# One deformable convolution and a sorted mixture of experts: VectorE instead of ScalarE copies the first layers' weights for the last 32 tiles

## The chip, the cores and the metric

One core of a Trainium2 chip runs the whole program. The metric is the device time of one execution in microseconds (us), as the median of several runs. A trace of one further execution comes from the hardware profiler.

## What is computed

The input x is 4 images of 64 x 64 pixels with 256 channels, in float32.

```python
x = x + dcnv2(layernorm(x))        # deformable 3x3 convolution, 256 -> 256 channels
t = layernorm(x)                   # 16384 tokens of 256 channels
p = softmax(t @ router_w.T)        # 8 experts, the best two are taken, weights normed to sum 1
x = x + t + sum over the two: weight * (gelu(t @ w1[e] + b1[e]) @ w2[e] + b2[e])
```

The deformable convolution reads, for each pixel and each of 9 taps, 4 corners at a computed place, weighs them, and multiplies the sum with the kernel.

## The kernel before

**Slots.** Every engine has its own program, and all are written along one counter of slots, 0 to 645 (`for slot in range(END)`). Nothing but semaphores ties the engines together, so one engine may be in slot 604 while another is in 605. Slots 0 to 575 (`SLOTS`) each hold one unit of the convolution: two gathers by GpSimd, a first corner by ScalarE, six multiply-adds by VectorE, transposes and matmuls by TensorE. Its last matmuls are in slot 578.

**Groups.** The tokens are sorted by expert in 9 groups. GpSimd scatters the rows of a group into a sorted buffer in memory (`usort`). The sorted rows are worked in 164 tiles of 2 x 128 rows; each half of a tile belongs to one expert. Results go to `ysort`, from where GpSimd gathers them back (`yg`, L484), two gathers for each block of 128 tokens, and VectorE adds them up.

**Tiles.** Tile `i` has a slot `TILE_SLOT[i]`, written down by a formula. Its steps stand at fixed distances from it:

- distance 0: TensorE turns the rows (`xin`, L991). TensorE and ScalarE each read two expert numbers of the tile from SBUF into registers (`value_load` of `tid`, L984 and L584). ScalarE then copies the two experts' first-layer weights out of `experts` into `wcur` (L586), two copies of 128 x 512;
- distance 1: ScalarE copies the turned rows out of PSUM (L574);
- distance 2: TensorE's first layer from `wcur` (16 matmuls, L1014); ScalarE copies two columns (`picked`, L561);
- distance 3: ScalarE's GELU, four instructions (L568);
- distance 4: TensorE's second layer (two bias matmuls L970, eight matmuls L973, which read `experts` directly); ScalarE copies the result out (L596), and SyncE stores it in `ysort`.

`wcur` has two buffers (`NW`), so the copy for tile `i` waits until the first layer of tile `i - 2` is done:

```python
at(act, l1, i - NW + 1)
place[i] = [act.value_load(...) for n in (2 * j, 2 * j + 1)]
```

TensorE's first layer waits for `w1_done`. Within a slot TensorE does the second layer, the turn, then the first layer. ScalarE does `picked`, GELU, the copy of turned rows, the register loads, the weight copy, `acc` (L591, which starts the sum of a block of tokens), and the result copy. `picked` waits for the second layer that TensorE does in the same slot.

**The tiles behind the convolution.** `FIRST_LATE` is the first tile whose slot is above 585. It is tile 132, in slot 586. Tiles 132 to 163 are the late ones: 32 tiles in slots 586 to 626. Up to slot 602 they stand two or three slots apart, from 602 on there is one in every slot.

**The combination.** Block `n` of 128 tokens is summed in slot `COMB_SLOT[n]`. ScalarE sets `acc` one slot ahead of it, GpSimd gathers in that slot, and VectorE adds twice (L810). The gather of block `n` waits for the sum of block `n - 3` (3 buffers of `yg`). Behind the convolution these slots are 609 to 640, one block in each. VectorE also sorts the last group there, in slots 591 to 595.

Of the kernel before, what the change touches and what calls it, by code (L numbers as in the profile page):

```python
# [10 lines left out]
NE = 8  # L11
# [39 lines left out]
NXIN, NACC, NYG, NW = 3, 4, 3, 2  # L51
NG = 3
W2_AT, B1_AT, ROW_AT, BLKW = KC * C, 2 * KC * C, 2 * KC * C + KC, 2 * KC * C + KC + 1
# [38 lines left out]
TILE_AT = {x: i for i, x in enumerate(TILE_SLOT)}  # L92
COMB_AT = {c: n for n, c in enumerate(COMB_SLOT)}
SCATTER_AT = {c: [n for n, d in enumerate(SCATTER_SLOT) if d == c] for c in SCATTER_SLOT}
FIRST_TILE = [sum(tiles(h) for h in range(g)) for g in range(len(GROUPS) + 1)]
NT = FIRST_TILE[-1]
GROUP_OF_TILE = [g for g in range(len(GROUPS)) for _ in range(tiles(g))]
# [30 lines left out]

FIRST_LATE = next(i for i, x in enumerate(TILE_SLOT) if x > SLOTS + LAG + 6)


# [37 lines left out]
def metaformer_kernel(nc, x, wc, bias_rows, low_c, pick_c, ones_c, upper_c, woff, offbias, rwt, wblk, ident_c, grid_c, above_c, shift_c,  # L171
# [3 lines left out]
    ALU, ACT = mybir.AluOpType, mybir.ActivationFunctionType  # L175
# [14 lines left out]
    with ctx:  # L190
# [3 lines left out]
        def sem(name):  # L194
            return ctx.enter_context(nc.semaphore(name))

        wc_sb = sb("wc_sb", [P, TAPS * KC * C])
        experts = sb("experts", [P, KC * (H + 2) * W])
        blocks = experts[:, 0:NE * BLKW]
        wcur = sb("wcur", [P, NW, 2, W2_AT])  # L200
# [22 lines left out]
        tef, tid = sb("tef", [P, 2 * MAX_TILES]), sb("tid", [P, NG, 2 * MAX_TILES], i32)  # L223
# [21 lines left out]
        def place_in(n):  # L245
# [18 lines left out]
        s_ident, s_first, s_const, s_wc, s_blocks = (sem(n) for n in ("s_ident", "s_first", "s_const", "s_wc", "s_blocks"))  # L264
# [18 lines left out]
        tanh_done, tw_done, sorting, counted, n_done, n_read, scanned, placed, pos_done = (  # L283
            sem(n) for n in ("tanh_done", "tw_done", "sorting", "counted", "n_done", "n_read", "scanned", "placed", "pos_done"))
        scattered = [sem(f"scattered{r}") for r in range(UR)]
        x_in = [sem(f"x_in{r}") for r in range(NXIN)]
        y_out = [sem(f"y_out{r}") for r in range(2)]
        w1_done, pick_done, x_tr, x_copied, l1, gelu, l2, y_done = (sem(n) for n in ("w1_done", "pick_done", "x_tr", "x_copied", "l1", "gelu", "l2", "y_done"))
        acc_set, out_done = sem("acc_set"), [sem(f"out_done{r}") for r in range(NACC)]
        y_in, comb = [sem(f"y_in{r}") for r in range(NYG)], sem("comb")  # L290

        def at(eng, s, value):

            if value > 0:
                eng.wait_ge(s, value)
# [193 lines left out]
        def _(act):  # L489
# [42 lines left out]
            place = {}  # L532
            for slot in range(END):
                i, part = a_step_at(slot)
# [27 lines left out]
                if (i := TILE_AT.get(slot - GELU)) is not None:  # L562
                    act.wait_ge(l1, i + 1)
                    at(act, l2, i - 1)
                    for h, first in enumerate(place.pop(i)):
                        for m in range(KC):
                            n = m * TILE + h * ROWS
# [7 lines left out]
                if (i := TILE_AT.get(slot - X_TURN)) is not None:  # L575
                    gi = GROUP_OF_TILE[i]
                    j = i - FIRST_TILE[gi]
                    if i == 0:
                        act.wait_ge(s_blocks, 16)
                        act.wait_ge(a_math, MATH * 2 * BATCH)  # L580
                    if j == 0:
                        act.wait_ge(pos_done, gi + 1)
                    at(act, l1, i - NW + 1)
                    place[i] = [act.value_load(tid[0:1, gi % NG, n:n + 1], min_val=0, max_val=(NE - 1) * BLKW) for n in (2 * j, 2 * j + 1)]  # L584
                    for h, first in enumerate(place[i]):
                        act.activation(wcur[:, i % NW, h, 0:W2_AT], experts[:, bass.ds(first, W2_AT)], ACT.Copy).then_inc(w1_done, 1)  # L586
                if (n := COMB_AT.get(slot + 1)) is not None:
                    s, t = divmod(n, BT)
                    act.wait_ge(kept, 2 * (s + 1))
# [18 lines left out]
        def _(dve):  # L608
# [190 lines left out]

            dve.wait_ge(s_const, 16 * 7)  # L800
            for slot in range(END):
                if (n := COMB_AT.get(slot)) is not None:
                    gi = GROUP_OF_SUPER[n // BT]
                    t = n - BT * GROUPS[gi][0]
                    dve.wait_ge(acc_set, n + 1)
                    dve.wait_ge(y_in[n % NYG], 32 * (n // NYG + 1))
                    for kk in range(2):
                        if kk:
                            dve.wait_ge(comb, 2 * n + 1)
                        dve.scalar_tensor_tensor(out=acc[:, n % NACC, :], in0=yg[:, n % NYG, kk, :], scalar=tw[:, gi % NG, t, kk:kk + 1],  # L810
                                                 in1=acc[:, n % NACC, :], op0=ALU.mult, op1=ALU.add).then_inc(comb, 1)
                if (s := super_at(slot, NORM)) is not None:
                    dve.wait_ge(rstd_done, s + 1)
                    dve.tensor_copy(mean[:, s % KEPT, :], mv[:, :, 0]).then_inc(kept, 1)
                    dve.tensor_tensor(std[:], veps[:], rstd[:], ALU.mult).then_inc(s_std, 1)
                    for t in range(BT):
                        dve.tensor_scalar(u[s % UR][:, t, :], u[s % UR][:, t, :], mv[:, t, 0:1], rstd[:, t:t + 1],
                                          ALU.subtract, ALU.mult).then_inc(u_done, 1)
                    dve.wait_ge(s_std, s + 1)
                    dve.tensor_scalar(std1[:, s % KEPT, :], std[:], 1.0, None, ALU.add).then_inc(kept, 1)  # L820
                if (s := super_at(slot, TOP)) is not None:
                    top_two(s)
                if (gi := group_at(slot, HOT)) is not None:
                    sort_hot(gi)
                if (gi := group_at(slot, TW)) is not None:
                    dve.wait_ge(tanh_done, gi + 1)
                    if gi >= NG:
                        dve.wait_ge(comb, 2 * BT * GROUPS[gi - NG][1])
                    for kk in range(2):
                        dve.tensor_scalar(tw[:, gi % NG, 0:tokens(gi), kk], tnh[:, 0:tokens(gi)], 0.5 - kk, 0.5, ALU.mult, ALU.add).then_inc(tw_done, 1)  # L830
                    dve.wait_ge(tw_done, 2 * (gi + 1))
                if (gi := group_at(slot, STARTS)) is not None:
                    sort_starts(gi)
                if (gi := group_at(slot, POS)) is not None:
                    sort_positions(gi)
                if slot < SLOTS:
                    s, p = divmod(slot, PAIRS)
                    dve.wait_ge(first_corner, 2 * slot + 2)
                    for q in range(1, CORNERS):
                        for t in range(2):  # L840
                            v = 2 * p + t
                            if q > 1:
                                dve.wait_ge(stt, 6 * slot + 2 * (q - 2) + t + 1)
                            sum_ = dst = bil[slot % BILS][:, t, :]
                            if slot >= IN_BANKS:
                                sum_ = psum[:, sum_bank(slot), t * C:(t + 1) * C]
                                dst = sum_ if q < CORNERS - 1 else dst
                            dve.scalar_tensor_tensor(out=dst, in0=ring[(2 * slot + t) % RING][:, q * C:(q + 1) * C],  # L848
                                                     scalar=plan_st[:, v // HU, q, v % HU:v % HU + 1], in1=sum_,
                                                     op0=ALU.mult, op1=ALU.add).then_inc(stt, 1)  # L850
                for h, step in enumerate((SUM0, SUM1)):
                    if (s := super_at(slot, step)) is not None:
                        add_residual(s, h)
                i, part = a_step_at(slot)
                if i is not None:
                    stage_one(i, part)

        @block.tensor
        def _(pe):
# [73 lines left out]
            for slot in range(END):  # L933
# [28 lines left out]
                if (i := TILE_AT.get(slot - L2)) is not None:  # L962
# [5 lines left out]
                    for h, first in enumerate(expert.pop(i)):  # L968
                        dst = psum[:, bank(i, 6), h * C:(h + 1) * C]
                        pe.matmul(dst, picked[:, i % NW, h, :].to_broadcast([P, P]), biases[:, 0, :], start=True, stop=False, skip_group_check=True)  # L970
                        for k in range(KC):
                            n = k * TILE + h * ROWS
# [3 lines left out]
                if (i := TILE_AT.get(slot - X_TURN)) is not None:  # L976
                    gi = GROUP_OF_TILE[i]
# [24 lines left out]
                    ins.then_inc(tr, 1)  # L1002
                if (i := TILE_AT.get(slot - L1)) is not None:
                    pe.wait_ge(x_copied, i + 1)
                    pe.wait_ge(w1_done, 2 * (i + 1))
                    at(pe, gelu, 2 * KC * (same_banks_before(i) + 1))
                    if i <= FIRST_LATE:
                        at(pe, y_done, i)
                    for h in range(2):
                        for m in range(KC):  # L1010
                            n = m * TILE + h * ROWS
                            for k in range(KC):
                                rows = xt[:, i % 2, k * TILE:(k + 1) * TILE].rearrange("p (a h q) -> p h a q", a=2, h=2)[:, h]
                                ins = pe.matmul(psum[:, bank(i, 5), n:n + ROWS].rearrange("p (a q) -> p a q", a=2),  # L1014
                                                wcur[:, i % NW, h, k * C + m * P:k * C + (m + 1) * P], rows, start=k == 0, stop=k == KC - 1)
                    ins.then_inc(l1, 1)
# [77 lines left out]
```

## Time and profile before

| | us |
|---|---|
| median of 3 runs | 2550.43 (2546.56 to 2552.70) |
| the profiled execution's own time | 2552.25 |
| span of its trace | 2550.4 |
| TensorE busy | 2316.8 (91%) |
| VectorE busy | 1885.0 (74%) |
| GpSimd busy | 1711.1 (67%) |
| ScalarE busy | 1576.1 (62%) |
| weight copies L586, 328 of them | 189.0 |

The span is the time from the first to the last instruction of the program in the trace; the profiled execution took 1.85 us more than that. Busy shares are means over the whole span, and the stretch behind the convolution (about the last 200 us) looks different from the rest. Between 2425 and 2512 us ScalarE is busy for 69.8 of 87 us, VectorE for 17.5 and GpSimd for 36.8. TensorE's granted clock is 1.00 in that stretch.

### The profile page before, as it was taken

The numbers are of one execution on the slowest core, as the hardware profiler recorded it, in microseconds if no ns is written. First come the engines' busy times: TensorE is split into PE (matmuls) and PEld (weight loads), VectorE is DVE, ScalarE is ACT, GpSimd is POOL, SyncE is SP. The second block draws the span as 40 slices with busy tenths as digits, with TensorE's granted clock in tenths as the row PEclk, the third lists the DMA queues.
The fourth block names the chain that finished last, engine by engine and source line by source line (L and its number), as shares of the span: only waits on it lengthen the run. The fifth ranks groups of instructions, "written<-read, shape, count | busy, mean of one in ns | idle before, by whom it ended". The sixth has DMA issues, their size and how long they took to land.

```text
span 2550.4 us, 48440 instructions
## 1 busy us (share of the span) xinstructions
PE 2316.8 (91%) x14358; PEld 2067.1 (81%) x14358; DVE 1885.0 (74%) x5488; ACT 1576.1 (62%) x3808; POOL 1711.1 (67%) x1735
## 2 busy tenths in 40 slices
PE   7798998968999999999999998999999997898895
PEld 6788987857898888888888987888888886787784
DVE  4788898867787789778877888778967896675012
ACT  4554654535666666667666776666666765576675
POOL 1665655777557777777777777777777777655345
PEclk9899999989999999999999999999999999999998
DMA  9999999989999999999999999999999998996465
GB/s 316 369 396 393 389 405 351 324 321 360 335 328 349 376 383 358 349 360 398 363 349 347 392 371 351 352 380 367 341 359 365 383 364 297 357 338 188 144 196 170
DMA packets 369422, 869.58 MB, mean 341 GB/s; under 512 B 49160, under 2 KB 178440, under 8 KB 368912
## 3 DMA queue, kind: packets, MB, share of 16 engines
q0 software_dynamic: 190464, 671.20, 70.8%
q1 hardware_dynamic: 177440, 193.70, 22.2%
q8 instruction: 124, 2.03, 0.3%
q10 hardware_dynamic: 1264, 1.59, 0.2%
q14 instruction: 130, 1.06, 0.1%
HBM read 724.43 MB, written 141.90 MB: 340 GB/s over the span
## 4 chain that ended last, share of the span: by engine, by line
PE 28%; DMA 23%; DVE 17%; POOL 14%; issue 9%; ACT 7%; ACTq 2%; SPq 1%; POOLq 0%; DVEq 0%
DMA arena<-corner_table,plan_st 14%; PE psum L929 11%; POOL arena L453 10%; DVE arena L848 5%; DMA xin<-usort 5%; PE psum L1014 5%; PE psum L973 5%; DVE psum L848 4%; PE psum L1001 3%; POOL usort L470 3%; ACT tile_buf L568 2%; DMA yg<-ysort,pos 2%; ACTq L584 1%; POOL yg L484 1%; PE psum L991 1%
## 5 line engine op out<-in xcount | busy, mean ns | idle before, releaser
L453 POOL DMA_INDIRECT arena<-corner_table,plan_st x1152 | 1134.2, 985 | 503.9 <-issue 244.8
L929 PE MATMUL psum<-wc_sb,bt 128*128 128x256 f32 x4608 | 1109.0, 384 | 28.4 <-ACT bt L557 28.3
L848 DVE SCALAR_TENSOR_TENSOR psum<-arena,plan_st,psum 128x256 f32<-128x256 f32 x1788 | 742.3, 483 | 305.0 <-ACT psum L552 302.9
L929 PEld LDWEIGHTS psum<-wc_sb,bt 128*128 128x128 f32 x4608 | 848.9, 192 | 128.9 <-ACT bt L557 30.5
L552 ACT ACTIVATE psum<-arena,plan_st 128x256 f32<-128x256 f32 x894 | 401.4, 475 | 244.5 <-DMA arena<-corner_table,plan_st 207.3
L557 ACT ACTIVATE bt<-psum 128x512 f32<-128x512 f32 x576 | 338.6, 588 | 185.2 <-PE psum L1001 183.3
L1001 PE MATMUL psum<-ident,arena 128*128 128x128 f32 x2304 | 354.4, 277 | 86.1 <-DVE arena L848 42.1
L1001 PEld LDWEIGHTS psum<-ident,arena 128*128 128x128 f32 x2304 | 284.0, 143 | 170.3 <-DVE arena L848 65.2
L848 DVE SCALAR_TENSOR_TENSOR arena<-arena,plan_st,psum 128x256 f32<-128x256 f32 x894 | 386.7, 473 | 0.0
L848 DVE SCALAR_TENSOR_TENSOR arena<-arena,plan_st 128x256 f32<-128x256 f32 x774 | 316.8, 477 | 88.3 <-ACT arena L552 87.8
L484 POOL DMA_INDIRECT yg<-ysort,pos x256 | 248.9, 972 | 148.8 <-issue 79.3
L973 PE MATMUL psum<-experts,tile_buf 128*128 x1312 | 333.0, 381 | 0.0
L1014 PE MATMUL psum<-tile_buf,wcur 128*128 128x128 f32 x2624 | 325.3, 278 | 2.8 <-ACT tile_buf L596 2.8
L470 POOL DMA_INDIRECT usort<-arena,pos x256 | 258.4, 1010 | 99.9 <-issue 77.6
L1014 PEld LDWEIGHTS psum<-tile_buf,wcur 128*128 128x128 f32 x2624 | 311.7, 195 | 4.3 <-issue 4.0
L568 ACT ACTIVATE tile_buf<-psum,experts 128x128 f32<-128x128 f32 x656 | 188.1, 377 | 124.3 <-PE psum L1014 124.1
L810 DVE SCALAR_TENSOR_TENSOR acc<-yg,tw,acc 128x256 f32<-128x256 f32 x256 | 123.7, 484 | 185.8 <-ACT acc L591 149.6
L552 ACT ACTIVATE arena<-arena,plan_st 128x256 f32<-128x256 f32 x258 | 127.0, 505 | 193.4 <-DMA arena<-corner_table,plan_st 190.0
L973 PEld LDWEIGHTS psum<-experts,tile_buf 128*128 128x128 f32 x1312 | 227.5, 191 | 22.8
L586 ACT ACTIVATE wcur<-experts 128x512 f32 x328 | 189.0, 625 | 80.6 <-issue 79.9
L970 PE MATMUL psum<-biases,picked 128*128 128x256 f32 x328 | 139.2, 424 | 21.0 <-ACT tile_buf L568 20.5
L991 PE MATMUL psum<-ident,xin 128*128 128x128 f32 x656 | 101.0, 277 | 21.2 <-DMA xin<-usort 18.0
(107 smaller groups left out, 1877.2 us busy)
## 6 DMA issues: line engine op xcount, KB each, us to landing
xin<-usort SPq DMA_DIRECT2D x164, 256.0 KB, 6.7
ysort<-tile_buf SPq DMA_DIRECT2D x164, 256.0 KB
arena<-in_x SPq DMA_DIRECT2D x64, 512.0 KB, 12.4
corner_table<-arena SPq DMA_DIRECT2D x128, 256.0 KB, 7.8
arena<-corner_table,plan_st POOLq DMA_INDIRECT x1152, 7.1
out<-acc SPq DMA_DIRECT2D x128, 128.0 KB
usort<-xin SPq DMA_DIRECT2D x40, 256.0 KB
experts<-in_wblk SPq DMA_DIRECT2D x1, 4108.0 KB, 16.4
```

What stands on the lines that cost most here:

```text
L453: pool.indirect_dma_start(ring[r], None, tables[s // BLOCKS], bass.IndirectOffsetOnAxis(ap=plan_st[:, v // HU, CORNERS, v % HU:v % HU + 1] ...
L470: pool.indirect_dma_start(usort[SORT_IN[gi]], bass.IndirectOffsetOnAxis(ap=pos[:, gi % NG, col + kk:col + kk + 1], axis=0), u[s % UR][:, t ...
L484: pool.indirect_dma_start(yg[:, n % NYG, kk, :], None, ysort[gi % NG], bass.IndirectOffsetOnAxis(ap=pos[:, gi % NG, col + kk:col + kk + 1] ...
L552: act.activation(dst, ring[r][:, 0:C], ACT.Copy, scale=plan_st[:, v // HU, 0, v % HU:v % HU + 1]).then_inc(first_corner, 1)
L557: act.activation(bt[:, q % 2, :], psum[:, turn_bank(q), :], ACT.Copy).then_inc(bt_done, 1)
L568: act.activation(hid[:, i % 2, n:n + ROWS].rearrange("p (q a) -> p a q", a=2), psum[:, bank(i, 5), n:n + ROWS].rearrange("p (a q) -> p a q ...
L586: act.activation(wcur[:, i % NW, h, 0:W2_AT], experts[:, bass.ds(first, W2_AT)], ACT.Copy).then_inc(w1_done, 1)
L848: dve.scalar_tensor_tensor(out=dst, in0=ring[(2 * slot + t) % RING][:, q * C:(q + 1) * C], scalar=plan_st[:, v // HU, q, v % HU:v % HU + 1 ...
L929: ins = pe.matmul(psum[:, h, t * C:(t + 1) * C], bt[:, q % 2, n:n + P], wc_sb[:, w:w + C], start=False, stop=k9 == TAPS - 1 and k == KC - ...
L973: ins = pe.matmul(dst, hid[:, i % 2, n:n + P], experts[:, bass.ds(first + W2_AT + k * C, C)], start=False, stop=k == KC - 1, skip_group_ch ...
L1001: ins = pe.transpose(psum[:, turn_bank(q), n:n + P], bil[q % BILS][:, t, k * P:(k + 1) * P], ident[:])
L1014: ins = pe.matmul(psum[:, bank(i, 5), n:n + ROWS].rearrange("p (a q) -> p a q", a=2), wcur[:, i % NW, h, k * C + m * P:k * C + (m + 1) * P ...
```

## The change

For the late tiles (`i >= FIRST_LATE`) the two weight copies leave ScalarE's program and stand in VectorE's, one slot later (`W1_LATE = 1`), at the head of VectorE's slot. VectorE reads the two expert numbers into registers of its own. ScalarE goes on reading them too, since `picked` and the GELU's bias need them, but it no longer waits for `l1` ahead of that. A new semaphore `w1_late` counts VectorE's copies, and TensorE's first layer of a late tile waits for it. For tiles 0 to 131 the copies stay on ScalarE; there the wait for `l1` now stands behind the register loads.

```diff
+W1_LATE = 1
 FIRST_LATE = next(i for i, x in enumerate(TILE_SLOT) if x > SLOTS + LAG + 6)
...
@@ scalar
-                    at(act, l1, i - NW + 1)
                     place[i] = [act.value_load(tid[0:1, gi % NG, n:n + 1], min_val=0, max_val=(NE - 1) * BLKW) for n in (2 * j, 2 * j + 1)]
-                    for h, first in enumerate(place[i]):
-                        act.activation(wcur[:, i % NW, h, 0:W2_AT], experts[:, bass.ds(first, W2_AT)], ACT.Copy).then_inc(w1_done, 1)
+                    if i < FIRST_LATE:
+                        at(act, l1, i - NW + 1)
+                        for h, first in enumerate(place[i]):
+                            act.activation(wcur[:, i % NW, h, 0:W2_AT], experts[:, bass.ds(first, W2_AT)], ACT.Copy).then_inc(w1_done, 1)
@@ vector
             for slot in range(END):
+                if (i := TILE_AT.get(slot - W1_LATE)) is not None and i >= FIRST_LATE:
+                    gi = GROUP_OF_TILE[i]
+                    j = i - FIRST_TILE[gi]
+                    if i == FIRST_LATE:
+                        dve.wait_ge(s_blocks, 16)
+                    if j == 0 or i == FIRST_LATE:
+                        dve.wait_ge(pos_done, gi + 1)
+                    at(dve, l1, i - NW + 1)
+                    for h, n in enumerate((2 * j, 2 * j + 1)):
+                        first = dve.value_load(tid[0:1, gi % NG, n:n + 1], min_val=0, max_val=(NE - 1) * BLKW)
+                        dve.tensor_copy(wcur[:, i % NW, h, 0:W2_AT], experts[:, bass.ds(first, W2_AT)]).then_inc(w1_late, 1)
                 if (n := COMB_AT.get(slot)) is not None:
@@ tensor
-                    pe.wait_ge(w1_done, 2 * (i + 1))
+                    if i < FIRST_LATE:
+                        pe.wait_ge(w1_done, 2 * (i + 1))
+                    else:
+                        pe.wait_ge(w1_late, 2 * (i - FIRST_LATE + 1))
```

## Rows read from the trace of the kernel before

**Rows 1.** The chain that ended last, 2400 to 2480 us, shares by line
```profile
by line: issue 19.4%; ACT tile_buf L568 16.3%; ACTq L584 15.4%; PE psum L1014 9.0%; PE psum L973 8.7%; ACT wcur L586 6.8%; ACT tile_buf L596 6.1%; ACT tile_buf L574 3.8%; ACT picked L561 3.8%; PE psum L991 2.5%; ACTq L568 2.4%; PE psum L970
```
**Rows 2.** Windows, slots 606 to 609 and 609 to 627: start and end, length, busy
```profile
2410.29:2423.07 12.78, 12.78 (x90) 11.88 (x90) 0.00 (x0) 9.63 (x30) 1.96 (x2) 1.00 0.36 113
2423.07:2509.75 86.68, 81.13 (x544) 70.71 (x542) 17.45 (x36) 68.74 (x199) 36.89 (x39) 1.00 0.63 191
```
**Rows 3.** Timeline of TensorE: start, length, instruction, idle before it and releaser
```profile
2406.46 1.95 PE L1014 MATMUL psum<-tile_buf,wcur 128*128 128x128 f32 x16
2410.29 0.38 PE L970 MATMUL psum<-biases,picked 128*128 128x256 f32 x1 [1.88 <-ACT tile_buf L568]
...
2423.07 0.38 PE L970 MATMUL psum<-biases,picked 128*128 128x256 f32 x1
...
2490.51 0.39 PE L970 MATMUL psum<-biases,picked 128*128 128x256 f32 x1 [0.57 <-ACT tile_buf L568]
...
2495.01 0.36 PE L970 MATMUL psum<-biases,picked 128*128 128x256 f32 x1
...
2509.75 0.39 PE L970 MATMUL psum<-biases,picked 128*128 128x256 f32 x1 [0.73 <-ACT tile_buf L568]
```
**Rows 4.** Timeline of ScalarE, one slot from weight copy to weight copy
```profile
2448.41 1.15 ACT L586 ACTIVATE wcur<-experts 128x512 f32 x2 [1.33 <-issue]
2449.46 0.58 ACT L591 ACTIVATE acc<-arena,mean,std 128x256 f32<-128x256 f32 x1
2449.95 0.57 ACT L596 ACTIVATE tile_buf<-psum 128x512 f32<-128x512 f32 x1
2450.43 0.28 ACT L561 ACTIVATE picked<-experts 128x1 fp32r x2
2450.62 1.13 ACT L568 ACTIVATE tile_buf<-psum,experts 128x128 f32<-128x128 f32 x4
2451.61 0.61 ACT L574 ACTIVATE tile_buf<-psum 128x512 f32<-128x512 f32 x1
2453.43 1.15 ACT L586 ACTIVATE wcur<-experts 128x512 f32 x2 [1.20 <-issue]
```
**Rows 5.** Timeline of ScalarE, slots 604 and 605
```profile
2407.39 1.15 ACT L586 ACTIVATE wcur<-experts 128x512 f32 x2 [2.55 <-issue]
...
2409.10 1.14 ACT L568 ACTIVATE tile_buf<-psum,experts 128x128 f32<-128x128 f32 x4
```
**Rows 6.** ScalarE's register loads L584, 2400 to 2515 us: duration ns min/median/max
```profile
L584 ACTq TENSOR_LOAD <-tid x48: 272/422/724, 2400.9 to 2509.6; - x48
L584 ACTq FUSED_REGOPS  x48: 152/152/152, 2401.5 to 2510.2; - x48
```
**Rows 7.** Groups of VectorE by shape, whole span: busy, mean ns, idle before
```profile
L721 DVE TENSOR_TENSOR arena<-psum,arena 128x512 f32<-128x512 f32 x64 | 43.7, 682 | 2.3 <-DMA arena<-in_x 2.3
...
L734 DVE COPY logit<-psum 128x32 f32<-128x32 f32 x32 | 5.9, 186 | 23.0 <-PE psum L949 22.9
...
L643 DVE CAST wcur<-wcur 128x288 f32<-128x288 int32 x8 | 2.5, 310 | 0.3
```
**Rows 8.** Timeline of VectorE, the sum of one block of tokens
```profile
2450.08 1.01 DVE L810 SCALAR_TENSOR_TENSOR acc<-yg,tw,acc 128x256 f32<-128x256 f32 x2 [4.15 <-ACT acc L591]
```
**Rows 9.** Timeline of GpSimd, behind the convolution
```profile
2446.20 0.95 POOL L484 DMA_INDIRECT yg<-ysort,pos  x1 [2.12 <-DVE acc L810]
2447.46 0.96 POOL L484 DMA_INDIRECT yg<-ysort,pos  x1 [0.30 <-issue]
...
2519.74 0.95 POOL L484 DMA_INDIRECT yg<-ysort,pos  x1 [1.07 <-DVE acc L810]
```
**Rows 10.** Timeline of VectorE in the convolution, at 408 us
```profile
408.14 0.31 DVE L643 CAST wcur<-wcur 128x288 f32<-128x288 int32 x1
```
**Rows 11.** Timeline of GpSimd, the same moment
```profile
408.21 1.12 POOL L453 DMA_INDIRECT arena<-corner_table,plan_st  x1
```
**Rows 12.** GpSimd's scatters L470, whole span: duration ns min/median/max
```profile
L470 POOL DMA_INDIRECT usort<-arena,pos x256: 965/993/2582, 455.1 to 2408.1; - x128
```

More of the change, by code:

```diff
@@ L287, in metaformer_kernel @@
         y_out = [sem(f"y_out{r}") for r in range(2)]
-        w1_done, pick_done, x_tr, x_copied, l1, gelu, l2, y_done = (sem(n) for n in ("w1_done", "pick_done", "x_tr", "x_copied", "l1", "gelu", "l2", "y_done"))
+        w1_done, w1_late, pick_done, x_tr, x_copied, l1, gelu, l2, y_done = (sem(n) for n in ("w1_done", "w1_late", "pick_done", "x_tr", "x_copied", "l1", "gelu", "l2", "y_done"))
         acc_set, out_done = sem("acc_set"), [sem(f"out_done{r}") for r in range(NACC)]
```

## The prediction

> **What bounds the kernel now.** The change only touches tiles 132 to 163, behind the convolution, so the share of busy time over the whole span (TensorE 91%) says nothing here; I read that stretch alone. First the chain of waits for 2400 to 2480 us [rows 1]. The reader is to see that it does not run along one engine. ScalarE's lines (L568, L596, L586, L574, L561), its register loads (ACTq L584, 15.4%) and its issue time hold most of it, and TensorE's L1014 and L973 the rest. The weight copy itself has 6.8%.
>
> Next the windows, cut at the starts of TensorE's second layer in slots 606, 609 and 627 [rows 2]. In slots 606 to 608, before ScalarE has `acc` to do, TensorE is busy for all of 12.78 us: three cycles of 4.26 us with no idle time. In the 18 slots from 609 to 626 the stretch takes 86.68 us, 4.816 us for each slot, and TensorE is idle for 5.55 us of it. Here ScalarE is the slower one. The timeline of TensorE [rows 3] names ScalarE's GELU (L568) as what ends such idle time: 0.57 us in one slot, 0.73 in another, none in the slot that starts at 2495.01.
>
> ScalarE's own slot [rows 4] goes without a stop from one weight copy to the next, 2448.41 to 2453.43, which is 5.02 us. From start to start it is 1.05 us for two weight copies, 0.49 for `acc`, 0.48 for the result, 0.19 for `picked`, 0.99 for the GELU, and 1.82 from the copy of turned rows to the next weight copy, of which 1.20 us are the idle time in front of the weight copy. That idle time is the register loads: one load takes 0.42 us in the middle, 0.27 to 0.72, and 0.15 for the operation behind it, twice [rows 6].
>
> **What the change removes.** ScalarE loses the two copies of each late tile, 1.05 us a slot [rows 4]. It keeps the register loads and their gap. Its average slot falls from 4.816 to about 3.77 us, and the slot of rows 4 from 5.02 to 3.97. Both are below TensorE's 4.26. So from slot 609 on TensorE should set the pace. The gain is not the 1.05 us that ScalarE loses, but what lies between ScalarE's pace and TensorE's.
>
> Would ScalarE still hold up TensorE in another way? `picked` waits for the second layer that TensorE does in the same slot, and the GELU stands behind it. From `picked` to the end of the GELU is 2450.43 to 2451.75 [rows 4], 1.32 us. Meanwhile TensorE does the turn and a first layer, and that layer alone is 1.95 us [rows 3]. The GELU is in time by at least 0.6 us, less some 0.1 to 0.3 us from an end to the waiting start. And ScalarE's 3.97 us leave 0.3 us free until the next second layer ends. So both loops close below 4.26 us, if narrowly.
>
> TensorE's cycle without waits is the first term. Bounds: 4.26 us, the mean of three cycles [rows 2], and 4.50 us, the cycle from 2490.51 to 2495.01 [rows 3], which ended with no wait for ScalarE. A second way to bound it is to take away only the idle time that TensorE had, 5.55 us in all [rows 2]; that gives 81.13 / 18 = 4.51 us, the same. I take the mean over these four cycles, (12.78 + 4.50) / 4 = 4.32 us. Steady slots: 18 x (4.816 - 4.32) = **8.9 us**; ends 5.6 and 18 x (4.816 - 4.26) = 10.0 us.
>
> A second term is a single stall. At 2410.29 TensorE had waited 1.88 us for the GELU of tile 139 [rows 3]. That tile's first layer was over before the next one started at 2406.46 [rows 3]. But ScalarE stood at the weight copy of tile 141, 2.55 us idle and then 1.15 us busy [rows 5], because that copy waits for the same first layer to give back its buffer. Only then came the GELU, at 2409.10 [rows 5]. With copy and wait gone, ScalarE reaches that GELU before its input is ready, and it runs beside the first layer of tile 140. The second layer starts when that one is done, 1.88 us earlier: **1.9 us**, ends 0 (if ScalarE's loads are late for another reason) and 1.9.
>
> Before slot 602 tiles stand two or three slots apart and TensorE waits for the GELU of the tile it just fed; ScalarE then has the copies behind it and idle time around them, so their removal costs and gives nothing but tenths of a us, which I leave out. Tiles 0 to 131 keep their copies. The `l1` wait that moved behind the register loads there was for a tile done slots before, so nothing.
>
> **What it adds.** VectorE gets 64 copies of 128 x 512 and 64 register loads. The trace has no such copy. Nearest rows: a single-source instruction takes 0.186 us for 32 elements and 0.310 for 288 [rows 7], 0.48 ns for each further element, so 0.310 + 224 x 0.00048 = 0.42 us for 512. Bounds: 0.31 us and the 0.68 us of a two-source instruction of 512 elements [rows 7]. I take 0.42, as the cast is the nearest in kind. The loads on VectorE I price by ScalarE's [rows 6], 0.42 + 0.15. A slot on VectorE: 2 x (0.57 + 0.42) + 1.01 for the sum of a block [rows 8] = 2.99 us; with both upper bounds 2 x (0.87 + 0.68) + 1.01 = 4.11 us. Either is under 4.26, and VectorE is idle for 4.15 us ahead of that sum now [rows 8]. In slots 587 to 608 it has no sum at all, and only the last group's sort.
>
> Is the copy in time? It waits for the first layer of tile `i - 2`, and its own first layer comes two slots later. Between are two cycles less one first layer, 2 x 4.32 - 1.95 = 6.7 us. The copy's half of the slot is 1.98 us, at most 3.10, and a sum may be in front of it, 1.01 us. That leaves over 2.5 us. Behind the copy in VectorE's queue are the sum of the same slot and, in slots 591 to 595, steps of the last sort. The sum comes up to 2 us later than its `acc`. SyncE's store and GpSimd's gather for the third block on wait for it. That gather has three slots, 13 us, and two gathers take 2 x 1.26 = 2.5 us [rows 9]. So no wait appears. The moved step issues no transfer, so SyncE's and GpSimd's queues are not passed by anything.
>
> VectorE and GpSimd run side by side in that stretch, and the new copies are single-source instructions within SBUF. At 408 us such an instruction lay beside a gather [rows 10], and the gather took 1.12 us in place of 0.95 [rows 9, 11]. Two such gathers make 2.9 us a slot, still below 4.3: nothing. The Trainium skill (SBUF — State Buffer, sections "SBUF: two separate sides" and "A bandwidth-pool intuition that's wrong") has a rule that speaks against the change: a VectorE instruction in a 2-port mode, which a float32 copy within SBUF is, holds a port pair alone, and GpSimd cannot write descriptors meanwhile; its example is a transfer of about 620 ns that takes about 3100 ns. By that figure, an estimate, a slot's two gathers would take 5 us longer and GpSimd would be the bound. The row at 408 us agrees that there is a loss but makes it 0.17 us.
>
> **The end.** From the gather at 2519.74 on, GpSimd's gathers run back to back [rows 9]. That gather waited 1.07 us for a sum, which hangs on ScalarE's `acc` in slot 628, so the whole run moves with the tiles. Before it GpSimd has idle time, 2.12 us in a slot [rows 9]. 18 slots shorter by 0.5 us use up 0.5 of that. So the gain reaches the end in full.
>
> **Sum.** 8.9 + 1.9 = 10.8 us from the profiled execution's 2552.25 gives 2541.5. That execution lies 1.8 us above the median of the runs shown, 2550.43, and the gain does not depend on this: 2550.43 - 10.8 = **2539.6 us**, 0.42% faster.
>
> **The rivals.**
>
> Rival 1, TensorE is the bound almost as much as ScalarE. TensorE reads the same registers and issues its queue behind waits, and its gaps ahead of the turn stay. For: 4.50 us in the one late cycle, and only 5.55 us idle in 86.68 [rows 2, 3]. Against: 4.26 three times in a row, with the same loads. If the cycle stays at 4.6 us and the stall at 2410 halves, the gain is 18 x 0.2 + 0.9 = 4.5 us: 2545.9.
>
> Rival 2, a new wait for VectorE's weights or for registers. With three engines reading the numbers, each load could go to its upper end, 0.72 us in place of 0.42 [rows 6]. ScalarE's slot would be 3.97 + 0.6 = 4.57 us and bind again: 18 x (4.816 - 4.57) + 1.9 = 6.3 us at best; with VectorE's copy late by 0.3 us in every slot as well, 0.9 us, no change, 2549.5.
>
> Rival 3, slower: gathers held up by VectorE's copies. It decides once two gathers take more than 4.82 us, each 2.41 with the 0.30 of issue in place of 1.26 [rows 9]. For: GpSimd's instructions do reach 2.58 us at times [rows 12]. Against: the row at 408 us. At 2.58 + 0.30 each, a slot is 5.76 us: 18 x (5.76 - 4.816) = 17 us more, less the 1.9: 2565.5. The port rule of the Trainium skill (SBUF — State Buffer, section "SBUF: two separate sides") describes this case; the trace has so far shown only its mild form.
>
> **How the numbers follow.** Chances: forecast 0.65, rival 1 0.17, rival 2 0.12, rival 3 0.06. The measurement tells about 0.2% from no change, 5.1 us. The forecast's own range: gain 5.6 to 11.9 us, 2538.5 to 2544.8; runs of one kernel spread by a few us, so I widen it downwards to 2535.5. Taking in rival 1 and the upper part of rival 2, 2535.5 to 2547.5 leaves out the rest of rival 2, rival 3 and a little. Faster by over 0.2%: nearly the whole forecast, a third of rival 1 and of rival 2, 0.72. Within: 0.21. Slower: rival 3 and a mishap of the others, 0.07.
>
> **What the profile after would show.** Right: the windows of slots 609 to 626 near 77.8 us with TensorE idle for under 1 us; idle time on ScalarE ahead of `picked`, released by TensorE's L973; no wait of L1014 for VectorE; copies of about 0.42 us on VectorE; the 1.88 us at 2410 gone; L484 still 0.95 to 1.1 us; the last 16 sums shifted as a block. Wrong: TensorE's second layer still released by L568 in most slots (rival 2), the turn behind gaps by issue at 4.5 us a slot (rival 1), or L484 over 2 us and sums waiting for yg (rival 3).

## The result and the profile after

The kernel after takes 2535.29 us (median of 16 runs, 2527.15 to 2542.42), the kernel before beside it 2548.32 us (16 runs, 2542.49 to 2556.38). The ratio is 0.9937 (95% interval 0.9928 to 0.9947), which on 2548.3 us is 16.1 us less, 13.5 to 18.4. The medians differ by 13.0 us and the two profiled spans by 13.8 (2550.4 to 2536.6). The forecast was 10.8 us less: the direction held, the size was too small, and the median fell 0.2 us outside the range.

Much of the difference between two executions comes from the convolution, which the change hardly touches: in the twelve traces whose convolution has all copies on ScalarE, the second layer of tile 132 (slot 590) starts anywhere between 2358.6 and 2369.7 us. So I also give, for each trace, the time from that start to the end of the span. It is 183.7 us before and 169.1 after, 14.6 us less.

First the windows of the kernel after, cut at the same two places as [rows 2], the starts of the second layer in slots 606, 609 and 627. Columns: start and end, length, then busy time of TensorE, its weight loads, VectorE, ScalarE and GpSimd, and the granted clock, DMA share and GB/s.

```profile
2408.53:2421.10 12.57, 12.57 (x93) 11.79 (x92) 2.90 (x7) 6.82 (x23) 4.38 (x5) 1.00 0.47 150
2421.10:2496.57 75.47, 75.47 (x543) 70.67 (x542) 33.01 (x72) 54.28 (x163) 36.29 (x38) 1.00 0.73 215
```

The 18 slots take 75.47 us in place of 86.68, 11.2 us less, and 4.193 us each. TensorE has no idle time left in them. The granted clock is 1.00, the upper of its two levels, before and after.

TensorE's timeline after, to be held against [rows 3]:

```profile
2401.93 0.39 PE L983 MATMUL psum<-biases,picked 128*128 128x256 f32 x1 [0.91 <-ACT tile_buf L569]
...
2408.53 0.36 PE L983 MATMUL psum<-biases,picked 128*128 128x256 f32 x1
...
2496.57 0.36 PE L983 MATMUL psum<-biases,picked 128*128 128x256 f32 x1
```

The second layer of slot 606 starts with no wait, where it had 1.88 us. From the second layer before it (2401.64 before, 2401.93 after) to this one are 8.65 us before and 6.60 after: 2.05 us less.

ScalarE's timeline after, one slot:

```profile
2448.61 0.32 ACT L562 ACTIVATE picked<-experts 128x1 fp32r x2 [1.12 <-PE psum L986]
2448.90 1.16 ACT L569 ACTIVATE tile_buf<-psum,experts 128x128 f32<-128x128 f32 x4
2449.92 0.61 ACT L575 ACTIVATE tile_buf<-psum 128x512 f32<-128x512 f32 x1
2450.83 0.60 ACT L593 ACTIVATE acc<-arena,mean,std 128x256 f32<-128x256 f32 x1 [0.29 <-issue]
2451.33 0.58 ACT L598 ACTIVATE tile_buf<-psum 128x512 f32<-128x512 f32 x1
2452.80 0.31 ACT L562 ACTIVATE picked<-experts 128x1 fp32r x2 [0.89 <-PE psum L986]
```

Two things changed against [rows 4]. The copies are gone, and ScalarE now waits for TensorE ahead of `picked`. But the gap of the register loads, 1.20 us in rows 4, is down to 0.29 us as well. I had kept that gap in ScalarE's slot. It is the clue that the rest of this document follows up.

VectorE and GpSimd after, timelines of one slot and of the start of the last run of gathers:

```profile
2447.26 1.16 DVE L814 COPY wcur<-experts 128x512 f32 x2 [2.10 <-PE psum L1030]
2448.34 1.00 DVE L823 SCALAR_TENSOR_TENSOR acc<-yg,tw,acc 128x256 f32<-128x256 f32 x2
```
```profile
2506.26 0.95 POOL L485 DMA_INDIRECT yg<-ysort,pos  x1 [1.06 <-DVE acc L823]
```

The two copies and the sum of a block follow each other, with 2.10 us of waiting for TensorE's first layer in front. The last run of gathers starts 13.5 us earlier than in [rows 9], behind the same kind of wait: the gain reaches the end as one block.

### The profile page after: what moved, and what is told of

Same layout as the page of the kernel before. It is cut to its first block, busy times and chain, and to the rows that moved or that the text cites. A ratio compares the mean times of both kernels' runs of the same rounds, so it can differ in the third digit from the quotient of the medians.

```text
span 2536.6 us, 48627 instructions
## 1 busy us (share of the span) xinstructions
PE 2315.0 (91%) x14358; PEld 2073.4 (82%) x14358; DVE 1913.8 (75%) x5552; ACT 1548.6 (61%) x3744; POOL 1718.9 (68%) x1735
## 4 chain that ended last, share of the span: by engine, by line
PE 35%; DMA 23%; DVE 15%; POOL 12%; issue 7%; ACT 5%; ACTq 1%; SPq 1%; POOLq 0%; DVEq 0%
DMA arena<-corner_table,plan_st 15%; PE psum L942 12%; POOL arena L454 8%; PE psum L1030 7%; PE psum L986 6%; DVE psum L861 5%; DMA xin<-usort 5%; DVE arena L861 5%; PE psum L1014 3%; POOL usort L471 2%; DMA yg<-ysort,pos 2%; PE psum L1004 2%; POOL yg L485 1%; DMA plan_st<-plans 1%; PE psum L911 1%
## 5 line engine op out<-in xcount | busy, mean ns | idle before, releaser
L1014 PE MATMUL psum<-ident,arena 128*128 128x128 f32 x2304 | 355.4, 278 | 90.5 <-DVE arena L861 45.0
L1014 PEld LDWEIGHTS psum<-ident,arena 128*128 128x128 f32 x2304 | 285.6, 143 | 173.0 <-DVE arena L861 66.8
L588 ACT ACTIVATE wcur<-experts 128x512 f32 x264 | 152.1, 624 | 53.5 <-issue 53.0
L983 PE MATMUL psum<-biases,picked 128*128 128x256 f32 x328 | 138.6, 422 | 13.5 <-ACT tile_buf L569 13.4
L598 ACT ACTIVATE tile_buf<-psum 128x512 f32<-128x512 f32 x164 | 96.3, 587 | 46.5 <-PE psum L986 46.3
```

The lines of the kernel that those rows point to most:

```text
L1014: ins = pe.transpose(psum[:, turn_bank(q), n:n + P], bil[q % BILS][:, t, k * P:(k + 1) * P], ident[:])
```

## The experiments

Eleven more kernels ran, each beside the kernel before. "Cycle" is TensorE's time for a slot, from the second layer of slot 610 to that of 627, divided by 17; in the dense versions it is the same stretch counted back from the last tile. The diffs below show the lines that matter; where a count of a wait has to follow, that line is left out.

| kernel | median us | ratio (95% interval) | cycle us | idle ahead of slot 606 us | tile 132 to the end us |
|---|---|---|---|---|---|
| before | 2548.32 | | 4.810 | 1.88 | 183.7 |
| after | 2535.29 | 0.9937 (0.9928 to 0.9947) | 4.192 | 0 | 169.1 |
| order only | 2537.17 | 0.9943 (0.9929 to 0.9958) | 4.214 | 0.81 | 171.3 |
| VectorE from slot 607 | 2535.62 | 0.9941 (0.9926 to 0.9957) | 4.197 | 0.81 | 170.5 |
| VectorE up to slot 606 | 2536.54 | 0.9938 (0.9922 to 0.9953) | 4.226 | 0 | 169.6 |
| nobody copies | 2532.50 | 0.9935 (0.9919 to 0.9950) | 4.193 | 0 | 168.8 |
| move only | 2535.25 | 0.9948 (0.9931 to 0.9966) | 4.271 | 0.82 | 171.6 |
| order, tiles 0 to 131 | 2547.23 | 0.9997 (0.9984 to 1.0010) | 4.825 | 1.89 | 183.6 |
| order, tiles 132 to 163 | 2536.21 | 0.9950 (0.9932 to 0.9967) | 4.222 | 0.81 | 172.1 |
| copies done twice | 2535.83 | 0.9950 (0.9932 to 0.9967) | 4.193 | 0 | 169.2 |
| dense slots, VectorE | 2527.91 | 0.9919 (0.9907 to 0.9932) | 4.193 | | 161.7 |
| dense slots, ScalarE | 2526.79 | 0.9920 (0.9905 to 0.9935) | 4.231 | | 162.8 |
| VectorE for all tiles | 2557.29 | 1.0036 (1.0023 to 1.0049) | 4.193 | 0 | 168.7 |

The column behind that is the stretch from the second layer of tile 132 to the end, from one trace each. Kernels that are alike behind the convolution show how far it can be trusted: before and "order, tiles 0 to 131" have 183.7 and 183.6, after and "VectorE for all tiles" 169.1 and 168.7, the two with the order alone 171.3 and 172.1.

### Only the place of the wait

```diff
-                    at(act, l1, i - NW + 1)
                     place[i] = [act.value_load(...) for n in (2 * j, 2 * j + 1)]
+                    at(act, l1, i - NW + 1)
```

> The copies stay on ScalarE for all tiles; only the wait for the first layer of the tile two before now stands behind the two register loads. The changed kernel has this for tiles 0 to 131 too, and its whole gain (13.0 us by medians, 13.8 us by the two profiled spans) may hold a part of it. Theory (TensorE's cycle behind the convolution): this order gives nothing beside the convolution, within 1 us; behind it, the copy of tile 141 stands 2.55 us idle for a wait and two register loads, and with the loads ahead of the wait some 1 us of that goes. So 0 to -2 us. Rival (the reordering beside the convolution gives the part of the gain that was not forecast, 3 us or more): -3 to -5 us.

Measured 0.9943, far beyond theory and rival. With every copy still on ScalarE this kernel has most of the gain, 12.4 us of 14.6 from tile 132 to the end, and a cycle of 4.214 us. I had only a rival for "part of the gain", and one at the wrong place. ScalarE's timeline in this kernel:

```profile
2440.86 1.15 ACT L568 ACTIVATE tile_buf<-psum,experts 128x128 f32<-128x128 f32 x4
2441.88 0.62 ACT L574 ACTIVATE tile_buf<-psum 128x512 f32<-128x512 f32 x1
2443.11 1.15 ACT L586 ACTIVATE wcur<-experts 128x512 f32 x2 [0.61 <-PE psum L1014]
2444.16 0.59 ACT L591 ACTIVATE acc<-arena,mean,std 128x256 f32<-128x256 f32 x1
...
2445.32 1.14 ACT L568 ACTIVATE tile_buf<-psum,experts 128x128 f32<-128x128 f32 x4
2446.32 0.61 ACT L574 ACTIVATE tile_buf<-psum 128x512 f32<-128x512 f32 x1
2446.98 1.15 ACT L586 ACTIVATE wcur<-experts 128x512 f32 x2
```

Ahead of the copy "issue" has become "PE psum L1014", and 1.20 us have become 0.61 and nothing. The loads are still there, but they now run while the GELU and the copy of turned rows are under way. In the kernel before the wait for the first layer stood in front of them; by [rows 3, 4] that layer ends about when the copy of turned rows starts, so the loads could only begin then. The trace of the kernel before shows it: the last matmul of that layer ends at 2451.53, the first load starts at 2451.57 and the copy of turned rows at 2451.61. In this kernel the first load of a tile starts at 2441.59, while the first layer runs on to 2442.66.

### Parts of the tiles on VectorE

Two complementary kernels hand VectorE only the tiles from slot 607 on, or only those up to slot 606; both keep ScalarE's new order for the others.

```diff
+FROM, TO = next(i for i, x in enumerate(TILE_SLOT) if x > 606), NT      # or FIRST_LATE, next(...)
...
-                    if i < FIRST_LATE:
+                    if not on_vector(i):                                # FROM <= i < TO
```

> VectorE copies only for the tiles of slots 607 to 626; tiles 132 to 144 keep the copies on ScalarE. Theory: the cycle of TensorE there falls from 4.82 to 4.19 us, 11.2 us, and the single stall of 1.9 to 2.0 us at slot 606 stays, since the copy of tile 141 is still on ScalarE: -11 us, with about 1.9 us idle ahead of the second layer of slot 606. Rival (the gain beyond the forecast comes from the first tiles behind the convolution): -8 to -9 us.

> The complement: VectorE copies for tiles 132 to 144 (slots 586 to 606), ScalarE for the rest. Theory: the stall at slot 606 goes (2.0 us) and the one of 1.6 us in slot 592 shrinks by 0.4: -2 to -3 us, the cycle from slot 609 on stays 4.82 us. Rival: -5 us or more.

Measured 0.9941 and 0.9938. The first has the cycle of its theory, but its stall at slot 606 was 0.81 us, not 1.9, and it gained more than the 11 us expected: 15.0 us by medians, 13.1 from tile 132 to the end. The second refutes the theory: it was to gain 2 to 3 us and gained nearly as much as the full change (14.1 us from tile 132 to the end), with the copies of the 20 fastest tiles on ScalarE. The new order serves wherever the copies are not moved.

### Nobody copies

VectorE's loads and copies are left out and the late tiles compute with what lies in `wcur`, so the result is wrong and only the time is of use.

```diff
...
-                    for h, n in enumerate((2 * j, 2 * j + 1)):
-                        first = dve.value_load(...)
-                        dve.tensor_copy(wcur[:, i % NW, h, 0:W2_AT], experts[:, bass.ds(first, W2_AT)]).then_inc(w1_late, 1)
```

> For tiles 132 to 163 nobody copies the first layer's weights: the layer computes with what is left in wcur, so this part of the computation is wrong and only its time is of use. VectorE does neither the register loads nor the copies. Theory (VectorE's copies are wholly hidden and cost GpSimd nothing that counts): the same as the changed kernel within 1 us, cycle 4.19 us. Rival (the copies still cost something on TensorE's path, by waits or by held-up gathers): faster than the changed kernel by 2 us or more, -16 to -20 us.

Measured 0.9935, cycle 4.193 us against 4.192. By medians this is 2.8 us below the kernel after, and 18.1 us below the kernel before it ran beside, which alone would speak for the rival. The traces decide: from tile 132 to the end it takes 168.8 us and the kernel after 169.1, so the rest lies in the convolution, where both run the same program. On TensorE's path VectorE's copies cost at most some tenths of a us.

### Only the move, and the order in two parts

In "move only" VectorE copies for the late tiles, and ScalarE's wait stays ahead of its loads.

```diff
+                    at(act, l1, i - NW + 1)
                     place[i] = [act.value_load(...) for n in (2 * j, 2 * j + 1)]
                     if i < FIRST_LATE:
-                        at(act, l1, i - NW + 1)
```

The other two keep all copies on ScalarE and put the wait behind the loads for `i < FIRST_LATE` or for `i >= FIRST_LATE` alone.

> The copies of tiles 132 to 163 are on VectorE as in the changed kernel, but ScalarE keeps its wait for the first layer of the tile two before, ahead of the two register loads, for every tile. The first four runs showed that the reordering alone gives the same 4.19 us cycle with the copies still on ScalarE. Theory A (ScalarE's slot had two parts that could each be spared, 1.05 us of copies and about 1.2 us of register loads exposed behind the wait; TensorE's 4.19 us is reached when either goes): ScalarE's slot is 4.82 - 1.05 = 3.77 us, so TensorE sets the pace, cycle 4.19 to 4.25 us, -10 to -13 us. Theory B (only the place of the wait matters, the move of the copies gives nothing by itself): the wait still ties the loads, the GELU behind them and the next second layer in a row, cycle 4.6 us or more, 0 to -4 us.

> Copies on ScalarE. Only for tiles 0 to 131 does the wait stand behind the register loads; for 132 to 163 it is as before. Theory A and B alike: these tiles stand two to four slots apart and the first layer that is waited for was done slots before, so the order is worth nothing, within 1 us, and the cycle from slot 609 on stays near 4.82 us. Rival C (a part of the gain comes from beside the convolution): -3 us or more.

> Copies on ScalarE. Only for tiles 132 to 163 does the wait stand behind the register loads. Theory A and B: all that the reordering gives, cycle 4.19 to 4.22 us from slot 609 on, stall at slot 606 about 0.8 us in place of 1.9, -12 to -14 us. Rival C: -8 to -10 us, the rest being beside the convolution.

Measured 0.9948, 0.9997 and 0.9950. The move alone also gives most of the gain (12.1 us from tile 132 to the end, cycle 4.271 us, just above the 4.25 expected), so theory B falls. Windows of slots 610 to 626, columns as above: the kernel before, move only, and order for the late tiles.

```profile
2427.98:2509.75 81.77, 76.67 (x511) 66.72 (x511) 16.48 (x34) 64.93 (x188) 32.95 (x36) 1.00 0.63 190
```
```profile
2422.31:2494.91 72.60, 72.36 (x514) 66.12 (x512) 30.46 (x68) 47.65 (x154) 33.70 (x36) 1.00 0.71 211
```
```profile
2429.48:2501.26 71.78, 71.78 (x514) 66.46 (x512) 16.48 (x34) 66.11 (x188) 33.35 (x35) 1.00 0.72 214
```

ScalarE's busy time in the last is 66.1 of 71.8 us, in move only 47.7 of 72.6: two very different ScalarEs, nearly one TensorE. In move only the exposed loads are still seen, 1.67 us idle by issue ahead of `acc`, and take the place that the copies left:

```profile
2443.00 0.61 ACT L575 ACTIVATE tile_buf<-psum 128x512 f32<-128x512 f32 x1
2445.29 0.60 ACT L593 ACTIVATE acc<-arena,mean,std 128x256 f32<-128x256 f32 x1 [1.67 <-issue]
```

Beside the convolution no worth of the order can be seen: 0.9997, between -4.1 and +2.6 us. So rival C falls too.

### Copies done twice

```diff
-                        dve.tensor_copy(wcur[:, i % NW, h, 0:W2_AT], experts[:, bass.ds(first, W2_AT)]).then_inc(w1_late, 1)
+                        for again in range(2):
+                            if again:
+                                dve.wait_ge(w1_late, 4 * (i - FIRST_LATE) + 2 * h + 1)
+                            dve.tensor_copy(wcur[:, i % NW, h, 0:W2_AT], experts[:, bass.ds(first, W2_AT)]).then_inc(w1_late, 1)
```

> The changed kernel with each of the 64 copies on VectorE done twice (the second waits for the first), so VectorE has some 0.9 us more in each late slot, about 4.1 us in all where it had 3.2 before it waits again. Theory (VectorE's copies have slack in time and hold up no gather that counts): the same as the changed kernel within 1 to 2 us, -12 to -14 us, cycle 4.19 us. Rival (port or queue: copies hold up GpSimd's gathers or the sums behind them): gathers L485 clearly longer than 0.95 us, sums late, -8 us or less gained.

Measured 0.9950, cycle 4.193 us. The groups of GpSimd in the kernel after, between 2420 and 2490 us, and in this kernel in the same stretch:

```profile
L485 POOL DMA_INDIRECT yg<-ysort,pos x35 | 33.6, 959 | 37.2 <-DVE acc L823 23.8 <-DMA ysort<-tile_buf 7.1 <-issue 6.4
```
```profile
L485 POOL DMA_INDIRECT yg<-ysort,pos x33 | 32.0, 968 | 38.7 <-DVE acc L826 25.4 <-DMA ysort<-tile_buf 7.6 <-issue 5.8
```

A gather takes 0.959 us with two copies in a slot and 0.968 with four, and the kernel before, with none, had 0.959 between 2425 and 2512 us. These means take in gathers with no copy beside them. Of the 34 gathers that start in this stretch of the kernel after, 15 had a copy running beside them for more than 0.05 us: they took 0.956 us in the mean, the 19 others 0.962. With the copies done twice it was 0.972 for 21 and 0.963 for 11. VectorE still waits 1.2 us for TensorE in each slot.

### Denser slots

With TensorE as the bound from slot 606 on, what was left was the spread slots in front of it, 5.8 us for a tile. The version with ScalarE's copies has the new order as well.

```diff
-            x += STEPS[g] if j else 0
+            x += (1.0 if x >= SLOTS + LAG + 9 else STEPS[g]) if j else 0
```

> The changed kernel with the tiles from 133 on in consecutive slots (133 in slot 589, 134 in 590, up to 163 in slot 619) in place of two or three slots apart up to 602. In the changed kernel TensorE waits 0.9 to 1.35 us for the GELU in each of these spread slots and takes 5.8 us for a tile. Theory (only the serial run from first layer to GELU to second layer sets 5.8 us there; with tiles side by side TensorE does one in 4.2 us): some seven tiles at 1.6 us less, 11 us less than the changed kernel, -22 to -26 us against the kernel before. Rival (something else then ends last: the scatter of the last groups, xin loads, the first gathers): 0 to 5 us less than the changed kernel.

> The same dense slots with all copies on ScalarE and the wait behind the register loads. Theory A (ScalarE with copies and hidden loads takes 3.8 to 3.9 us a slot, below TensorE's 4.19): the same as the dense slots with VectorE's copies, within 2 us. Rival (ScalarE with copies has too little slack, so moving them to VectorE pays once the slots are dense): slower than the dense version with VectorE by 3 us or more.

Measured 0.9919 and 0.9920, some 7 to 9 us below the kernel after by medians. Both beat the kernel before. Against the kernel after, the intervals of the ratios still overlap (0.9932 and 0.9928 are the ends that meet), and the traces decide: 161.7 and 162.8 us from tile 132 to the end in place of 169.1. The gain is less than the 11 us expected. From the second layer of tile 132 to that of tile 139 the kernel after takes 2367.52 to 2408.53, 41.0 us; the dense one takes 2363.70 to 2397.37, 33.7 us. The difference is 7.3 us, because the first of these seven steps still takes 8.06 us and only the other six average 4.27. Which engine copies matters little here too: the medians differ by 1.1 us one way (2527.91 and 2526.79 us), the traces behind tile 132 by 1.1 us the other way.

### VectorE for all tiles

```diff
+FROM, TO = 0, NT
```

> VectorE copies for all 164 tiles, beside the convolution too. There VectorE has six multiply-adds a slot on the path of the convolution's chain. Theory (a part of the convolution is paced by VectorE, ScalarE's copies lie in its idle time): 132 tiles x about 1.2 to 2 us on VectorE, of which a good part shows: slower than the changed kernel by 30 to 150 us. Rival (VectorE waits for ScalarE's first corner there, 303 us in all, and takes the copies in that idle time): within 5 us of the changed kernel or faster.

Measured 1.0036: 9 us slower than before, 22 us slower than the kernel after by medians, less than the 30 us of the theory's lower end and more than the 5 us of the rival. The loss lies in the convolution: behind tile 132 this kernel is as fast as the kernel after (168.7 and 169.1 us), but it gets there 20.2 us later. The groups of VectorE show the cost:

```profile
L825 DVE COPY wcur<-experts 128x512 f32 x328 | 147.6, 450 | 150.0 <-issue 75.8 <-PE psum L1041 71.1 <-DVE tid L801 0.7
```

147.6 us of copies, and as much idle time in front of them. Far less than their sum shows in the time. VectorE's wait for ScalarE's first corner was 278.1 us between 500 and 2200 us in the kernel after and is 154.5 us here, so part of the copies may have fallen into that wait. ScalarE was also relieved, from 1074.8 to 955.5 us busy in that stretch, and the two are not parted here.

## Why the prediction came out as it did

- **TensorE sets the pace from slot 609 on: right.** Its idle time there is gone, ScalarE waits ahead of `picked`, as foretold.
- **The cycle, 4.32 us with ends 4.26 and 4.50: the step that failed.** Measured 4.193. The term of 8.9 us was 11.2. I took busy time without an idle sign for TensorE's own pace, in the window of slots 606 to 608 [rows 2], in the cycle of 4.50 us and in 81.13 / 18. It was not. Two lines of TensorE in the kernel before, and one of ScalarE:

```profile
2416.99 1.95 PE L1014 MATMUL psum<-tile_buf,wcur 128*128 128x128 f32 x16
2418.85 0.38 PE L970 MATMUL psum<-biases,picked 128*128 128x256 f32 x1
```
```profile
2417.66 1.14 ACT L568 ACTIVATE tile_buf<-psum,experts 128x128 f32<-128x128 f32 x4
```

The second layer at 2418.85 starts 1.86 us after the first layer does; in the kernel after that is 1.70 to 1.71 us in every cycle from slot 609 on. It starts 0.054 us after the GELU's end, as the one at 2410.29 does, which is shown with 1.88 us of idle time. So it waited for ScalarE too. The 0.15 us don't show as idle time, because the records of the 16 matmuls reach 1.95 us from their start, past the point where the next matmul could begin. That cycle, 4.35 us, made 4.26 out of 4.21, 4.35 and 4.22; the same three slots take 12.57 us after, 4.19 each.

In slots 610 to 627 of the kernel before, 17 of the 18 second layers start 0.053 or 0.054 us after a GELU's end, and none in the kernel after. ScalarE paced nearly every slot, though only 5.55 us show as idle; TensorE's busy time for the same work fell from 81.13 to 75.47 us [rows 2 and the windows above].

The cycle of 4.50 us is the one exception. There the turn came 1.13 us after the last four matmuls of L973 had begun (2491.71), against 0.86 to 0.87 us in the three cycles of slots 606 to 608. TensorE's own register loads stood in front of it; one of them took 0.72 us. This was no fixed part of TensorE's pace either: such delays at the turn make 2.1 us of the 11.2, and they are gone after. The way from the first layer to the next second layer makes 8.4.

- **The stall at slot 606, 1.9 us: right in size**, 2.05. The parts can be read from the experiments: the new order alone, or the move alone, leaves 0.81 us of it, and both together leave none. That agrees with the prediction, which had both the copy and its wait gone there.
- **Tenths left out in the spread slots: 0.50 us** in all, of them 0.43 at the second layer of slot 593, whose GELU no longer stands behind a copy (6.21 us from second layer to second layer before, 2366.73 to 2372.94, and 5.78 after, 2367.52 to 2373.30).
- **Sum.** From tile 132 to the end: 11.2 + 2.05 + 0.50, and two parts that the forecast did not have, 0.2 in slots 606 to 608 and 0.6 behind slot 627, make 14.6 us. The spans differ by 13.8 only because the convolution of the traced execution after ended 0.8 us later. What the ratio's interval allows beyond 14.6 us can't be placed by two traces.
- **"It keeps the register loads and their gap": wrong.** The diff itself took the wait away from in front of the loads, and I costed that at nothing. In the cycle I had priced what "move only" does, with the loads' gap kept: its cycle is 4.271 us, and 18 x (4.816 - 4.271) = 9.8 us. So of the 2.3 us that my 8.9 was short, some 0.9 come from the false floor alone and some 1.4 from the loads' gap, which went too. ScalarE's slot lost 1.05 us of copies and 0.9 us of exposed loads (1.20 to 0.29), and either loss was enough for most of the gain. The moved copies, which give the change its name, are not needed for that part: 11.6 to 12.4 of the 14.6 us are there with all copies on ScalarE. That the forecast came as near as it did is in part luck: I had seen one of two causes, and the two do not add.
- **"The `l1` wait that moved for tiles 0 to 131: nothing": right**, 0.9997.
- **VectorE's copy, 0.42 us: right**, 0.428 in the middle. TensorE waited for no copy.
- **Rival 1** (cycle near 4.6 us) fell; **rival 2** (three engines' register loads slow each other) too: a load on VectorE took 0.304 us in the middle, and in "move only", where each of ScalarE's 46 late loads coincides with one of another engine, ScalarE's took 0.280.
- **Rival 3 and the port rule.** It fell: gathers with a copy beside them took 0.956 us, and 0.972 with the copies done twice. The Trainium skill (SBUF — State Buffer, section "SBUF: two separate sides") says that such a copy locks GpSimd out of writing descriptors; the example in the page's section "A bandwidth-pool intuition that's wrong", of about 620 ns becoming about 3100 ns, did not come up here. My reading of the row at 408 us, 1.12 us as a mild form of that lock, was not sound: the kernel before has a gather of 1.207 us between 2425 and 2512 us, where VectorE copies nothing.

## What to carry to other kernels

A wait in front of a register load hides the load's price in an idle time that reads "issue". Put the wait directly in front of the instruction that needs it, and let the loads run under earlier work, before work is moved to another engine. When a diff moves work and also moves a wait, cost the two apart and try each alone: here each gave some 12 us and both together 14.6. And a stretch in which an engine shows no idle time is not yet its floor. Compare its starts with the ends of what it waits for: a start that always follows another engine's end by the same 0.05 us is a wait, shown as idle time or not.

## What the runs showed of the hardware that was not expected

One register load on ScalarE took either about 0.28 us or, mostly, 0.5 to 0.7 us, so a median of such loads says little. With the copies on ScalarE the median was 0.422 us before [rows 6] and 0.288 us with the new order, but the means were 0.434 and 0.400 us: before, the first load of a tile was mostly the long one (0.52 us in the middle, the second 0.29), and with the new order the second (0.53, the first 0.28). Neither a wait ahead of the loads nor loads of other engines at the same time is enough for a long one: "move only" has both, with a median of 0.280 us and a mean of 0.365. Why some take twice as long stays open.
